# Norm and projections ahead of the small heads: seven of eight tiles inside the cross-attention, projections by halves

## What was changed

`norm_stage` and `project_small_heads_stage` are no longer called ahead of the small heads. `LeadNorm` norms tiles 0 to 6 inside the cross-attention: in layer 0 within the last batch, together with two mask casts and the angle steps (`between_last`), in layer 1 in the last two batches. Tile 7 is normed at the start of `small_heads_stage`. `Projection` makes q, k and V by halves of four tiles: the first half at the end of the cross-attention's block (in layer 1, q around the last transposes of the attention), the second at the start of the small heads. In layer 0 the last pair's three output groups go to three banks of PSUM instead of one. In layer 0 ScalarE now copies V, VectorE adds the rotated first half and GpSimd the second. The fillers of the two removed stages go with them. Semaphores and small tiles are renamed or shared accordingly.

```diff
...
-def l0_stage(nc, m, dram):
+def l0_stage(nc, m, dram, lead, project, angles):
...
+    LAST_BANKS = (7, 4, 5)
...
+                angles.load(sp)
                 sp.wait_ge(rest_loaded, 16 * (len(m.loads) - m.n_first_loads))
...
                 by_pair(pe, pe_batch)
-                for g in range(len(GROUPS)):
-                    output(pe, PAIRS - 1, g)
+                lead.turn(pe, 0, 0)
+                lead.turn(pe, 1, 1)
+                pe.wait_ge(o_copied, 2 * PAIRS)
+                for g, (lo, hi) in enumerate(GROUPS):
+                    for h in range(lo, hi):
+                        ins = nc.tensor.matmul(ps[:, LAST_BANKS[g], (h - lo) * TW:(h - lo + 1) * TW], on[:, h, :],
+                                               m.nv0[:, h, :], start=True, stop=True)
+                    ins.then_inc(y_ready, 1)
+                lead.copied.wait(pe, 1)
+                project.product(pe, 0, 0, 2)
+                project.product(pe, 1, 0, 3)
+                project.product(pe, 2, 0, 6)
+                project.product(pe, 3, 0, 0)
+                lead.copied.wait(pe, 2)
+                project.values(pe, 0, 1)
...
                 copy_output(act, 1, PAIRS - 1, False)
+                lead.copy(act, 0, 0)
+                lead.copy(act, 1, 1)
...
+                    elif k == 7:
+                        lead.root(pool, 0)
...
+                    if not follow:
+                        between_last(dve, k)
+            def between_last(dve, k):
+                V = nc.vector
+                if k == 0:
+                    dve.wait_ge(rest_loaded, 16 * (len(m.loads) - m.n_first_loads))
+                    V.tensor_copy(m.causal_bf[:], m.masks[:, 0:BANK]).then_inc(casted, 1)
+                    V.tensor_copy(m.strided_bf[:], m.masks[:, BANK:2 * BANK]).then_inc(casted, 1)
+                elif k == 2:
+                    angles.split_high(dve)
+                elif k == 4:
+                    dve.wait_ge(x_steps, 1 + 8 * (PAIRS - 1))
+                    lead.part(dve, 0)
+                elif k == 6:
+                    angles.reduce(dve)
+                elif k in (8, 10):
+                    dve.wait_ge(casted, 2)
+                    lead.rows(dve, 0, *((0, 4) if k == 8 else (4, 7)))
+                elif k == 12:
+                    angles.quarter(dve)
...
                 by_pair(dve, dve_batch)
-                dve.wait_ge(rest_loaded, 16 * (len(m.loads) - m.n_first_loads))
-                V.tensor_copy(m.causal_bf[:], m.masks[:, 0:BANK]).then_inc(casted, 1)
-                V.tensor_copy(m.strided_bf[:], m.masks[:, BANK:2 * BANK]).then_inc(casted, 1)
                 for g in range(len(GROUPS)):
-                    add_output(dve, PAIRS - 1, g)
-                dve.wait_ge(casted, 2)
+                    add_output(dve, PAIRS - 1, g, LAST_BANKS[g])
                 dve.wait_ge(x_steps, 1 + 8 * PAIRS)
                 norm_steps.close(chain.n)
...
-def project_small_heads_stage(nc, m, name, w, rope, bias):
...
+class LeadNorm:
+    def __init__(self, nc, m, sb, parts, eps):
+        self.nc, self.m, self.parts, self.eps = nc, m, parts, eps
+        self.st6, self.mv = sb("st6", [P, PAIRS, 6]), sb("mv", [P, PAIRS, 2])
+        self.ve, self.rstd = sb("ve", [P, PAIRS]), sb("rstd", [P, PAIRS])
+        self.measured, self.ve_ready, self.rstd_ready, self.rows_ready, self.turned, self.copied = (m.tally(n) for n in (
+            "router_or_rows_steps", "less_or_variance_ready", "rstd_of_rows_ready", "gates_or_rows_ready",
+            "gates_or_rows_turned", "gates_or_rows_copied"))
+    def part(self, dve, part):
+        V, (lo, hi) = self.nc.vector, self.parts[part]
+        for t in range(lo, hi):
+            ins = V.bn_stats(self.st6[:, t, :], self.m.X[:, t, :])
+        ins.then_inc(self.measured.sem, 1)
+        self.measured.wait(dve, 2 * part + 1)
+        for t in range(lo, hi):
+            ins = V.bn_aggr(self.mv[:, t, :], self.st6[:, t, :])
+        ins.then_inc(self.measured.sem, 1)
+        self.measured.wait(dve, 2 * part + 2)
+        V.tensor_scalar(self.ve[:, lo:hi], self.mv[:, lo:hi, 1], self.eps, None, ALU.add).then_inc(self.ve_ready.sem, 1)
+    def root(self, pool, part):
+        lo, hi = self.parts[part]
+        self.ve_ready.wait(pool, part + 1)
+        self.nc.gpsimd.tensor_tensor(self.rstd[:, lo:hi], self.ve[:, lo:hi], self.m.nhalf[:, 0:hi - lo], ALU.pow
+                                     ).then_inc(self.rstd_ready.sem, 1)
+    def rows(self, dve, part, lo, hi):
+        m = self.m
+        self.rstd_ready.wait(dve, part + 1)
+        for t in range(lo, hi):
+            self.nc.vector.tensor_scalar(m.Y[:, t, :], m.X[:, t, :], self.mv[:, t, 0:1], self.rstd[:, t:t + 1],
+                                         ALU.subtract, ALU.mult).then_inc(self.rows_ready.sem, 1)
+    GROUPS = ((0, 4), (4, 7), (7, 8))
+    def turn(self, pe, group, bank):
+        lo, hi = self.GROUPS[group]
+        for t in range(lo, hi):
+            self.rows_ready.wait(pe, t + 1)
+            ins = self.nc.tensor.transpose(self.m.ps[:, bank, (t - lo) * P:(t - lo + 1) * P], self.m.Y[:, t, :],
+                                           self.m.ident[:])
+        ins.then_inc(self.turned.sem, 1)
+    def copy(self, act, group, bank):
+        lo, hi = self.GROUPS[group]
+        self.turned.wait(act, group + 1)
+        self.nc.scalar.copy(self.m.xT[:, lo * P:hi * P], self.m.ps[:, bank, 0:(hi - lo) * P]).then_inc(self.copied.sem, 1)
+    def close(self):
+        n = len(self.parts)
+        for tally, count in ((self.measured, 2 * n), (self.ve_ready, n), (self.rstd_ready, n), (self.rows_ready, PAIRS),
+                             (self.turned, 3), (self.copied, 3)):
+            tally.close(count)
+class Projection:
+    def __init__(self, nc, m, w, rope, bias):
+        self.nc, self.m, self.w, self.rope, self.bias = nc, m, w, rope, bias
+        self.made, self.copied, self.own, self.zeroed = (m.tally("project_" + n) for n in (
+            "made", "copied", "dve_steps", "values_zeroed_and_rotated_added"))
+        self.n_qk = 4 if rope else 2
+    def product(self, pe, n, half, bank):
+        self.nc.tensor.matmul(self.m.ps[:, bank, :], self.w[n][:], self.m.xT[:, half * BANK:(half + 1) * BANK],
+                              start=True, stop=True).then_inc(self.made.sem, 1)
+    def values(self, pe, half, bank):
+        for t in range(4):
+            at = 4 * half + t
+            ins = self.nc.tensor.matmul(self.m.ps[:, bank, t * P:(t + 1) * P], self.m.xT[:, at * P:(at + 1) * P],
+                                        self.w[-1][:], start=True, stop=True)
+        ins.then_inc(self.made.sem, 1)
+    def value_parts(self, half, bank):
+        m = self.m
+        for batch in range(2):
+            rows, tiles = slice(S * batch, S * batch + S), slice(4 * half, 4 * half + 4)
+            yield (m.V[rows, tiles, :, 16 * batch:16 * batch + 16],
+                   m.ps[rows, bank, :].rearrange("p (t h c) -> p t h c", h=HP, c=16), rows)
+    def set_values(self, pool):
+        m, G = self.m, self.nc.gpsimd
+        G.memset(m.V[:], 0.0).then_inc(self.zeroed.sem, 1)
+        for batch in range(2):
+            self.zeroed.wait(pool, batch + 1)
+            G.memset(m.V[S * batch:S * batch + S, :, :, 32 + batch:33 + batch], 1.0).then_inc(self.zeroed.sem, 1)
+        self.zeroed.wait(pool, 3)
+    def turn_by(self, dve, dst, bank, table):
+        m = self.m
+        self.nc.vector.tensor_tensor(dst.rearrange("p (b i) -> p b i", i=S),
+                                     m.ps[:, bank, :].rearrange("p (b i) -> p b i", i=S),
+                                     table[:].unsqueeze(1).broadcast_to([P, PAIRS, S]), ALU.mult
+                                     ).then_inc(self.own.sem, 1)
...
+                def first_pairs_rotated():
+                    lead.turn(pe, 2, 7)
+                    lead.copied.wait(pe, 3)
+                    project.product(pe, 0, 1, 4)
+                    project.product(pe, 1, 1, 5)
+                    project.values(pe, 1, 7)
+                    copied.wait(pe, 2)
+                    scores(0)
+                    scores(1)
+                    turn_probs(0)
+                    own.wait(pe, 8)
+                    project.product(pe, 2, 1, 4)
+                    project.product(pe, 3, 1, 5)
+                    copied.wait(pe, 4)
+                    values(0)
+                def first_pairs():
+                    lead.turn(pe, 2, 4)
+                    lead.copied.wait(pe, 3)
+                    project.product(pe, 0, 1, 5)
+                    project.product(pe, 1, 1, 3)
+                    project.values(pe, 1, 6)
+                    scores(0)
+                    scores(1)
+                    own.wait(pe, 2)
+                    copied.wait(pe, 4)
+                    turn_probs(0)
+                    own.wait(pe, 4)
+                    values(0)
+                if project.rope:
+                    first_pairs_rotated()
```

(167 more changed lines are left out.)

11 lines of the change are left out of this document (6 added, 5 removed).

## The computation

```python
def _layernorm(x, axis=-1, eps=1e-05):
    m = jnp.mean(x, axis=axis, keepdims=True)
    v = jnp.var(x, axis=axis, keepdims=True)
    return (x - m) / jnp.sqrt(v + eps)

# layer 0: small heads with rotated q and k, causal
x = x + _L0_xattn_ref(_layernorm(x), ctx_768, ...)
x = x + _L0_attn_ref(_layernorm(x), W_q, W_k, W_v, W_o, ...)
    # q = (x @ W_q.T).reshape(b, s, H, D).transpose(0, 2, 1, 3), k and v alike
    # q, k = _rope(q, k)        # q * cos + _rotate_half(q) * sin
    # attn = softmax(where(attend, q k^T * SCALE, -inf)); out = attn v
x = x + _L0_ffn_ref(_layernorm(x), ...)
# layer 1: small heads with biases, strided causal mask
x = x + _L1_xattn_ref(ctx_768, _layernorm(x), mask_BxS2_bk0, ...)
x = x + _L1_attn_ref(_layernorm(x), Wq, bq, Wk, bk, Wv, bv, Wp, bp)
x = x + _L1_ffn_ref(_layernorm(x), ...)
```

## The kernel as it stood

| | before |
|---|---|
| time, median of 3 runs | 1204.17 us (1197.84 to 1204.45) |
| the profiled execution, its own time | 1202.24 us |
| its span in the trace | 1200.5 us |
| instructions | 20796 |
| TensorE matmuls busy | 1101.3 us, 92% |
| VectorE busy | 785.2 us, 65% |
| ScalarE busy | 564.6 us, 47% |
| GpSimd busy | 596.4 us, 50% |
| granted TensorE clock, mean | 0.962 |

### Its profile

One profiled execution on the slowest core, in us unless ns is written; L12 is line 12 of the kernel. 1 busy time (PEld: TensorE's weight loads), 2 busy tenths in 40 slices (PEclk: granted clock), 3 DMA queues, 4 the chain that ended last, 5 costly groups with the idle time before them and its releaser, 6 DMA issues. The chain is left out here.

```text
span 1200.5 us, 20796 instructions
## 1 busy us (share of the span) xinstructions
PE 1101.3 (92%) x7158; PEld 858.9 (72%) x7179; DVE 785.2 (65%) x1903; ACT 564.6 (47%) x980; POOL 596.4 (50%) x502
## 2 busy tenths in 40 slices
PE   6999999999999889899987999789999878989998
PEld 4667777777777547556665998669899764758897
DVE  5467786786777458499955798777888733841112
ACT  2577777777777405334442333353344322434431
POOL 5467766775776235256761334476566504520110
PEclk9999999999999889899998999899999978989999
DMA  6153311321230000022102233624354100010110
GB/s 134 42 148 74 82 41 41 71 52 41 44 79 1 1 1 1 24 61 63 43 2 63 62 85 77 132 57 116 94 125 111 36 1 1 1 54 24 48 36 18
DMA packets 115859, 65.58 MB, mean 55 GB/s; under 512 B 91356, under 2 KB 110921, under 8 KB 115785
## 3 DMA queue, kind: packets, MB, share of 16 engines
q1 hardware_dynamic: 115784, 64.62, 22.7%
HBM read 63.86 MB, written 0.52 MB: 54 GB/s over the span
## 5 line engine op out<-in xcount | busy, mean ns | idle before, releaser
L545 POOL TENSOR_TENSOR l_probs_low<-l_probs,l_probs_high 128x512 fp32r<-128x512 f32 x96 | 127.8, 1331 | 130.2 <-ACT l_probs L504 130.2
L503 ACT ACTIVATE l_probs_high<-ps 128x512 fp32r<-128x512 f32 (+1 forms) x208 | 124.8, 600 | 83.9 <-PE ps L398 82.6
L2340 DVE SCALAR_TENSOR_TENSOR X<-ps,gates,X 128x128 f32<-128x128 f32 x328 | 88.4, 342 | 115.3 <-PE ps L2211 115.0
L615 DVE TENSOR_REDUCE l_mx<-ps 128x1 fp32r<-128x1602 f32 x64 | 116.8, 1825 | 64.4 <-PE ps L375 64.4
L643 DVE TENSOR_TENSOR l_probs_low<-l_probs,l_probs_high 128x512 fp32r<-128x512 f32 (+1 forms) x112 | 118.2, 1061 | 27.2 <-ACT l_probs L504 27.0
L2268 ACT ACTIVATE e_hid<-ps,e_b 128x1024 f32<-128x1024 f32 x68 | 75.9, 1117 | 125.3 <-PE ps L2201 125.3
L2211 PEld LDWEIGHTS ps<-e_w,e_hid 128*128 128x128 f32 x1088 | 125.4, 192 | 5.3 <-ACT e_hid L2268 1.9
L2211 PE MATMUL ps<-e_w,e_hid 128*128 128x128 f32 x1088 | 127.1, 276 | 0.9 <-issue 0.9
L504 ACT ACTIVATE l_probs<-ps 128x512 f32<-128x512 f32 (+1 forms) x208 | 123.9, 596 | 0.0
L1682 POOL TENSOR_TENSOR l_krec<-l_n,nhalf 128x26 f32<-128x26 f32 x16 | 71.6, 4478 | 65.2 <-DVE l_n L1976 65.0
L396 PE MATMUL ps<-l_u_high,l_ctxT_high 97*128 97x512 f32 (+1 forms) x208 | 89.1, 428 | 1.8 <-ACT l_probs L504 0.8
(11 more groups left out here) (367 smaller groups left out, 2464.6 us busy)
## 6 DMA issues: line engine op xcount, KB each, us to landing
l_ctxT<-in_ctxT SPq DMA_DIRECT2D x32, 600.4 KB, 4.8
ctx_nat<-in_ctx SPq DMA_DIRECT2D x16, 576.0 KB
l_ctx<-in_ctx SPq DMA_DIRECT2D x16, 576.0 KB
wide_context<-in_ctx SPq DMA_DIRECT2D x9, 576.0 KB
e_w<-in_w SPq DMA_DIRECT2D x18, 256.0 KB, 3.0
e_w<-in_w SPq DMA_DIRECT2D x64, 64.0 KB, 1.9
e_context<-in_ctx SPq DMA_DIRECT2D x7, 576.0 KB
X<-in_x SPq DMA_DIRECT2D x1, 512.0 KB, 4.0
```

Of the source, the lines that this page charges most:

```text
L503: nc.scalar.activation(ph[0:r, s, :], score, ACT.Exp).then_inc(probs_high, 1)
L545: return nc.gpsimd.tensor_tensor(out, x, high, ALU.subtract)
L615: nc.vector.tensor_reduce(mx[:, b, r:r + 1], ps[:, MAXB:MAXB + 4, :].rearrange("p c n -> p (c n)")[:, 0:CTX + 1], axis=AX.X, op=ALU.max).t ...
L2340: V.scalar_tensor_tensor(out=m.X[:, tile, :], in0=ps[:, bank + tile // 4, (tile % 4) * P:(tile % 4 + 1) * P], scalar=m.gates[:, tile, e:e ...
```

## Timing with the edit

Faster: a run takes 2.7% less time than it did.

The changed kernel takes 1167.94 us (median of 4 runs, 1166.11 to 1168.70), against 1203.36 us for the kernel before (4 runs, 1197.84 to 1204.45): a ratio of 0.9729, 95% interval 0.970 to 0.9758. That is 29 to 36 us less.

What follows compares the result with a forecast made beforehand. Two serial stretches, from the cross-attention's last X update to the small heads' first operand, were to shorten where no engine is the bottleneck. Sum 29 us, less 3 for the clock: 1204.2 - 26.5 = 1177.7 us, range 1169 to 1186.

Steps and rivals of the forecast that it cites:

- Which stretches bound the kernel: Cross-attention's last update of X to the small heads' first GpSimd operand: 24.6 us in layer 0, 20.2 in layer 1.
- Layer 0's first operand 17.6 us earlier: Layer 0's small heads: first operand on GpSimd at 424.2 us instead of 441.78.
- the sum: Forecast gains of both layers before the clock deduction, put at 29 us.
- the block's end: Layer 0's cross-attention block would end near 418.5 us by TensorE instead of 417.2 by X.
- The angle steps against the rotation in the first pairs: Layer 0's first pair: angle steps leave, about as much rotation enters, minus 0.3 us.
- Layer 1, 12 us: Layer 1's small heads: GpSimd's root and clearing of V end at about 997 us, 12 us earlier than 1009.08.
- The 1.6 us that six tiles' statistics were to cost: Layer 1, between batches 14 and 15: statistics make it about 1.6 us late, as VectorE waits only 0.42 us for TensorE.
- Transposes and two half products: Layer 1, ahead of the output projection: they push X back 1 us.
- The 3 us taken off for the clock: Small heads' start: without fillers, some products and first scores run at the lower clock level; 3 us off the gain.
- The mean clock of 0.73: Kernel before, 414 to 432 us: clock 0.73 although filler matmuls kept TensorE busy.
- The rival: Delayed last cross-attention tiles and half-clock small heads, 3 to 4 us on some 8 pairs each: 1208 us; slower 0.01.

## Looking back

### Why the prediction was right in direction and 10 us short

The main cause of the measured gain is that two serial chains, in which no engine was the bottleneck, got shorter: in the traces the last values matmul to the first operand of layer 0's small heads went from 32.28 to 12.20 us, and the last update of X to the first operand of layer 1's from 20.23 to 4.90. With only layer 0 changed the kernel took 1.75% less (21 us), with only layer 1 changed 1.07% (13 us), and together that is, within the noise, the 2.7% of the whole. It has two parts of about equal size. Projections by halves, with the casts, the angle steps and the three output banks, which were not timed apart, bring 15 us without any early norm (1183.92 us, ratio 0.9873); norming seven tiles early brings the other 15 to 17.5 (1168.83 against 1183.92 us, both with the first half of the projections at the start of the small heads).

Point by point:

- Which stretches bound the kernel, and that both would shorten: right. The chains were read from the timeline of the kernel before, and the traces show the gain there.
- Layer 0's first operand 17.6 us earlier: the mechanism is right, its size was 20.1 us. This term of the sum was mis-sized, because the block's end was over-counted. The three output groups were put at 4.1 us after the last values matmul and the four half products at 3.8 us, TensorE's end of the block at 9.0; with three banks and at full clock the groups gave way to the products after 2.6 us (411.98 to 414.54), those took 3.4 (to 417.98), and TensorE was done at 7.1 (419.03). That is 1.9 of the 2.5 us. The groups before ran in 2.4 us steps only because each waited for VectorE to empty the one bank; the new ones are one run of 16 matmuls.
- The angle steps against the rotation in the first pairs, a loss of 0.3 us: from the first maximum to the second pair's divided output it took 14.29 us instead of 14.70, so nothing was lost there. What the sum left out stands ahead of it: the second half of the projections comes before the first scores on TensorE. First operand to first maximum grew from 3.06 to 5.76 us in layer 0 and from 3.74 to 5.62 in layer 1, 4.6 us together.
- Layer 1, 12 us: right in size, 12.9 by the ratio of that layer alone. The 1.6 us that six tiles' statistics were to cost between batches 14 and 15 was 1.4: with layer 1 alone that stretch took 15.12 us instead of 13.69. Transposes and two half products were to push X back by 1 us, it was 0.97. In the profiled run of the whole change this cost could not be seen, since the same instructions ran at a higher clock, 34.45 us instead of 39.54.
- The 3 us taken off for the clock: the place and the sign were right, the reason given was not. The products and first scores behind the new wait did run at the lower level: the granted clock was 0.51 right after the 3.6 us in which TensorE had nothing to do. With fillers in that wait it stayed at 1.00, and first operand to first maximum was 3.16 and 4.18 us, so the low clock cost 4.0 of the 4.6 us above. The Trainium skill, in "TensorE: Matmul & The Clock Gate", under "What's actually happening", says of this gate that "the default state is throttled, and activity releases the throttle"; the trace agrees, with the 2.4 GHz level up to the wait and the 1.2 GHz level right behind it, and with fillers no fall. But the prediction laid the cost on the fillers of the removed stages, and those were worth nothing: taken out of the kernel before, they changed its time by a factor of 1.0006 (0.9989 to 1.0023). There they still ran at half clock when the first normed rows were ready and put the transposes off by 3 us, and then the projections ran at full clock; without them the transposes came earlier and the first products ran at half clock. The mean clock of 0.73 that the prediction leaned on hid this: it was 0.61 from 417 to 425.5 us and 1.00 from 425.5 to 434. Whether the 4 us can be won back is open: with fillers in the new wait the whole kernel took 1165.72 us against 1167.94, by the ratios 1.7 us less, known to about 5 us.
- The rival, slower because TensorE would run whole small-head stages at half clock: it did not happen. The second to the eighth pair took 33.42 us, against 33.27. Its own figures, 24 to 32 us more against a gain of 29, give about 1199 to 1207 us rather than 1208.

The sum was put at 29 us; its terms give 29.3, and the 26.5 us then taken off 1204.2 stand for 29.5 less 3. Against that, the stretches that the change touches, with layer 1's tail at the 2.40 us that it costs at equal clock, add up to 29.3 us in the traces, after the 4.6 us of later scores. The ratio gives 32.6 us (29.1 to 36.1), the medians 35.4, and the kernel before was at 1203.4 rather than 1204.2, which makes the 10 us of the times themselves. So of the 6 us by which the forecast gain fell short of the ratio, 3 are accounted for: layer 0's chain was 2.5 us shorter than forecast, layer 1's chain 0.9, and in the pairs behind the chains 0.7 us were won instead of 0.3 lost; against that stand 1.6 us more of delay at the first scores than the 3 taken off. That errors of both signs were in it makes part of the nearness luck. The other 3 us lie inside the interval and are not settled; the profiled executions differ by 2 to 5 us at places where the code is the same.

### What to carry to other kernels

When a stage boundary is a chain of small steps over all engines, move what needs only finished data into the stage before, and cut the rest so that the next stage starts on its first half; each of the two was worth about 15 us here, and the place of the first half made no difference that shows (0.9727 against 0.9729): what the one block gains by ending earlier, the next one spends on the products. Before counting on fillers or fearing their loss, take them out and time it. Here neither taking them out of the old stages nor putting them into the new wait gave a difference clear of the noise, although the traces show 4 us less at the new wait. And when two traces are compared, find a stretch of unchanged code first and see by how much it moves.

### What the runs showed of the hardware that was not expected

Norming one tile on VectorE took 1.91 us in layer 1 and 1.45 in layer 0 where it started just behind GpSimd's clearing of V, and ended when that ended (969.14 + 1.92 = 971.06, 969.23 + 1.91 = 971.14). With the first half of the projections moved to the start of the small heads, in layer 0 the clearing was over (416.88 + 1.91 = 418.79) before the same instruction started at 420.01, and it took 0.34 us. In the changed kernel itself the same instruction took 0.35 us in layer 1 at 960.66, where GpSimd ran nothing beside it. The Trainium skill, "SBUF — State Buffer", section "SBUF: two separate sides", calls the port pair that VectorE and GpSimd share an exclusive lock: a VectorE instruction in one of the modes that use two ports and a GpSimd instruction exclude each other, and whichever starts first holds the pair for its whole length. The traces agree, with the row 0.1 to 0.5 us behind the clearing at the start, ending within 0.1 us of it, and 1.91 against 0.34 us; that the row runs in such a mode no run here shows. It sits on the path in the changed kernel: TensorE's transpose of tile 7 and the second half of the projections wait for this row. Clearing V earlier without another change was not tried.

The same code ran at a different granted clock in different executions, without any change near it. Layer 1's tail took 34.45 us in the profiled run of the change and 39.54 with layer 1 alone, at clocks of 0.88 to 1.00 and 0.72. The stretch right behind layer 0's last pair took 13.13 us at 0.92 in that same run and 15.0 to 15.7 us at 0.69 to 0.77 in the seven other traces. From the last pair to the first expert the kernel before took 160.31 us and the one with layer 1 alone changed 158.06. A single pair of traces is good for chains of waits, and was off by up to 5 us here for stretches that are full of matmuls.
